# Cross-attention folded per sequence: context keys multiplied into Wq, context values into Wo, in one decoder layer on one core

## What was changed

The product of Wq with the keys, one 512 x 1232 matrix per sequence, is computed once and split into 16-bit halves, `mhi` and `mlo`; so is the product of the values with Wo, padded to ten tiles of 128 rows, the bias `bo` among them (`vhi`, `vlo`). In a turn the scores come straight from `xhi`, `xlo` and the first matrix. The probabilities are transposed in ten tiles of 128, split into `pthi` (ScalarE) and `ptlo` (VectorE), and multiplied with the second; the per-head product with the values is gone. The residual stays in place in eight slots, the loop over turns is unrolled, and the ternary rounding is done between the steps that make the matrices, with w2 loaded after w1 is done.

```diff
+            for w, (wt, got) in enumerate(((wk, "wk_in"), (wv, "wv_in"))):
+                pe.wait_ge(S[got], 16)
+                for g, (j0, nj) in enumerate(GROUPS):
+                    dst = opened(w * len(GROUPS) + g)
+                    for j in range(nj):
+                        for k in range(KC):
+                            mm = pe.matmul(dst[:, j * B * M_CTX:(j + 1) * B * M_CTX], wt[:, k, (j0 + j) * P:(j0 + j + 1) * P],
+                                           ctxT[:, :, k], start=(k == 0), stop=(k == KC - 1))
+                    mm.then_inc(S["unit_full"], 1)
+            pe.wait_ge(S["q_in"], 16)
             pe.wait_ge(S["const_set"], 6)
-            pe.wait_ge(S["kv_in"], 32)
-            pe.wait_ge(S["ctx_in"], 16)
+            for j in range(PAIRS):
+                dst = opened(KV_UNITS + j)
+                for k in range(KD):
+                    tr = pe.transpose(dst[:, k * P:(k + 1) * P], wq[:, k, j * P:(j + 1) * P], ident[:, :])
+                tr.then_inc(S["unit_full"], 1)
+            pe.wait_ge(S["q_turned"], Q_UNITS)
+            for k in range(KD):
+                for g, (j0, nj) in enumerate(GROUPS):
+                    u = M_FIRST + (k * len(GROUPS) + g) * 2
+                    dst = [opened(u), opened(u + 1)]
+                    pe.wait_ge(S["kv_put"], kv_puts(g))
+                    for j in range(nj):
+                        for s in range(2):
+                            mm = pe.matmul(dst[s][:, j * B * M_CTX:(j + 1) * B * M_CTX], wqT[s * HD:(s + 1) * HD, j0 + j, k * P:(k + 1) * P],
+                                           KT[s * HD:(s + 1) * HD, j0 + j].rearrange("p b m -> p (b m)"), start=True, stop=True)
+                    mm.then_inc(S["unit_full"], 2)
+            pe.wait_ge(S["o_in"], 16)
...
+                for t in range(NT):
+                    dst = opened(M_FIRST + M_UNITS + b * NT + t)
+                    mine = pairs_of(t)
+                    for j in mine:
+                        at = STRIP[j] + t * P - j * 2 * M_CTX
+                        mm = pe.matmul(dst[:, :], VS[:, b, at:at + P], wo[:, j, :], start=(j == mine[0]), stop=(j == mine[-1] and t < NT - 1))
+                    if t == NT - 1:
+                        mm = pe.matmul(dst[:, :], one_hot, bo_row, start=False, stop=True)
+                    mm.then_inc(S["unit_full"], 1)
+                pe.wait_ge(S["absum"], 2 * b + 2)
+                pe.matmul(bank[7][:, 2 * b:2 * b + 2], ones[:, :], asum[:, 2 * b:2 * b + 2], start=True, stop=True).then_inc(S["abs_all"], 1)
...
+                for part in range(2):
+                    if live(m, 2):
+                        if part == 0:
+                            pe.wait_ge(S["p_done"], c2 + 1)
+                            if c2 >= 1:
+                                pe.wait_ge(S["ptlo"], c2 * 3)
+                        else:
+                            pe.wait_ge(S["ptlo"], c2 * 3 + 1)
+                        for g in ((0, 1), (2,))[part]:
+                            t0, nt, at = PROBS[g]
+                            for i in range(nt):
+                                t = t0 + i
+                                tr = pe.transpose(bank[3 + at][:, i * P:(i + 1) * P], pr[:, c2 % 2, t * P:(t + 1) * P], ident[:, :])
+                            tr.then_inc(S["ptT"], 1)
...
+                    for h0, nh in HEADS_OF:
+                        cols = slice(h0 * M_CTX, (h0 + nh) * M_CTX)
+                        mm = split_matmul(pe, bank[h0 // 6][:, 0:nh * M_CTX], lambda k: xhi[:, k, :], lambda k: xlo[:, k, :],
+                                          lambda k: mhi[:, k, b, cols], lambda k: mlo[:, k, b, cols], KD)
+                    mm.then_inc(S["sc_full"], 1)
...
+                    pe.wait_ge(S["ptlo"], c2 * 3 + 3)
+                    if c2 >= 1:
+                        pe.wait_ge(S["cst"], (c2 - 1) * CH["cst"] + 1)
+                    split_matmul(pe, bank[7][:, :], lambda t: pthi[:, t, :], lambda t: ptlo[:, t, :],
+                                 lambda t: vhi[:, b, t, :], lambda t: vlo[:, b, t, :], NT).then_inc(S["wo_full"], 1)
...
+            for v in range(M_UNITS):
+                fused_hi(v)
+            magnitudes(0, w1_cols, "w1_in")
+            for v in range(M_UNITS, M_UNITS + NT + 4):
+                fused_hi(v)
+            ternary(0, w1_cols)
+            for v in range(M_UNITS + NT + 4, M_UNITS + V_UNITS):
+                fused_hi(v)
+            magnitudes(1, w2_cols, "w2_in")
+            ternary(1, w2_cols)
...
+            def probs_hi(ch, g):
+                t0, nt, at = PROBS[g]
+                act.wait_ge(S["ptT"], ch * 3 + g + 1)
+                if g == 0 and ch:
+                    act.wait_ge(S["wo_full"], ch)
+                act.activation(pthi[:, t0:t0 + nt, :], bank[3 + at][:, 0:nt * P].rearrange("p (k t) -> p k t", k=nt),
+                               ACT.Copy, scale=PSCALE).then_inc(S["pthi"], 1)
...
+                if live(m, 2):
+                    probs_hi(m - 2, 0)
+                    probs_hi(m - 2, 1)
...
+                    act.activation(pr[:, (m - 1) % 2, 0:CW], pr[:, (m - 1) % 2, 0:CW], ACT.Exp, scale=SCALE / CSCALE).then_inc(S["p_exp"], 1)
+                if live(m, 2):
+                    probs_hi(m - 2, 2)
...
+            for v in range(M_UNITS + NT):
+                fused_lo(v)
+            rounded(0)
+            for v in range(M_UNITS + NT, M_UNITS + V_UNITS):
+                fused_lo(v)
+            rounded(1)
...
+            def probs_lo(ch, g):
+                t0, nt, at = PROBS[g]
+                dve.wait_ge(S["pthi"], ch * 3 + g + 1)
+                dve.scalar_tensor_tensor(out=ptlo[:, t0:t0 + nt, :], in0=bank[3 + at][:, 0:nt * P].rearrange("p (k t) -> p k t", k=nt),
+                                         scalar=PSCALE, in1=pthi[:, t0:t0 + nt, :], op0=ALU.mult, op1=ALU.subtract).then_inc(S["ptlo"], 1)
...
                 if softmax:
                     dve.wait_ge(S["sc_full"], m)
                     for gr in range(3):
                         h0, nh, src = heads_of(gr)
                         dve.tensor_reduce(hm[:, h0:h0 + nh], src, AX.X, ALU.max).then_inc(S["pstep"], 1)
+                if attended:
+                    probs_lo(m - 2, 0)
+                    probs_lo(m - 2, 1)
                 if gelued:
                     if output:
                         dve.wait_ge(S["h2_set"], m - 5)
...
+                        dve.wait_ge(S["ptT"], (m - 2) * 3)
                     for gr in range(3):
                         h0, nh, src = heads_of(gr)
                         behind("pstep", m - 1, gr + 1)
                         dve.tensor_tensor(part[:, h0 * M_CTX:(h0 + nh) * M_CTX].rearrange("p (h m) -> p h m", h=nh), src,
                                           hm[:, h0:h0 + nh].unsqueeze(2).broadcast_to([P, nh, M_CTX]), ALU.subtract).then_inc(S["p_sub"], 1)
+                if attended:
+                    probs_lo(m - 2, 2)
                 if gelued:
                     hidden(2)
                     hidden(3)
 
-                if live(0, age, cc):
+                if live(m, 0):
                     dve.wait_ge(S["xhi"], m + 1)
-                    dve.tensor_tensor(xlo[:, :, :].rearrange("p k t -> p (k t)"), bank[2][:, :],
-                                      xhi[:, :, :].rearrange("p k t -> p (k t)"), ALU.subtract).then_inc(S["xlo"], 1)
-
-                if attended:
-                    for gr in range(2):
-                        dve.wait_ge(S["ohi"], (m - 2) * 2 + gr + 1)
-                        dve.tensor_tensor(olo[:, gr * 4:gr * 4 + 4, :].rearrange("p h t -> p (h t)"), bank[3 + gr][:, :],
-                                          ohi[:, gr * 4:gr * 4 + 4, :].rearrange("p h t -> p (h t)"), ALU.subtract).then_inc(S["olo"], 1)
+                    dve.tensor_tensor(xlo.rearrange("p k t -> p (k t)"), bank[2][:, :],
+                                      xhi.rearrange("p k t -> p (k t)"), ALU.subtract).then_inc(S["xlo"], 1)
 
...
+                    row = x[:, (m - 2) % SLOTS, :]
                     dve.wait_ge(S["wo_full"], m - 1)
-                    dve.wait_ge(S["x1b_set"], m - 1)
-                    if not isinstance(m, int) or m >= 4:
-                        dve.wait_ge(S["x2b_set"], m - 3)
-                    dve.scalar_tensor_tensor(out=x2[:, cc % 2, :], in0=bank[7][:, :], scalar=1 / WSCALE, in1=x1b[:, (c - 2) % NC, :],
+                    dve.scalar_tensor_tensor(out=row, in0=bank[7][:, :], scalar=1 / (CSCALE * PSCALE), in1=row,
                                              op0=ALU.mult, op1=ALU.add).then_inc(S["cst"], 1)
```

More of the change, by code:

```diff
@@ L1006 @@
 KF = DF // P
-PW = 2 * M_CTX
-PER_BANK = 3
+CW = H * M_CTX
+NT = -(-CW // P)
+PRW = NT * P
+ONE = CW
+GROUPS = ((0, 3), (3, 3), (6, 2))
 SCALE = HD ** -0.5
+CSCALE = 64.0
+PSCALE = 256.0
 MAGIC = 1.5 * 2.0 ** 23
@@ L1013, with strip_starts @@
 LAST = 6
+SLOTS = 8
+HEADS_OF = ((0, 6), (6, 6), (12, 4))
+PROBS = ((0, 4, 0), (4, 4, 1), (8, 2, 0))
+def strip_starts():
+    starts = [0]
```

(204 more changed lines are left out.)

275 lines of the change are left out of this document (111 added, 164 removed).

## What the kernel has to compute

```python
NUM_HEADS, HEAD_DIM, Q_DIM, KV_DIM, INNER = 16, 64, 512, 256, 1024   # M = 77 context rows
qh = (q @ Wq).reshape(B, N, NUM_HEADS, HEAD_DIM).transpose(0, 2, 1, 3)
kh = (kv @ Wk).reshape(B, M, NUM_HEADS, HEAD_DIM).transpose(0, 2, 1, 3)
vh = (kv @ Wv).reshape(B, M, NUM_HEADS, HEAD_DIM).transpose(0, 2, 1, 3)
scores = jnp.einsum('bhnd,bhmd->bhnm', qh, kh) * scale
attn = jax.nn.softmax(scores, axis=-1)
out = jnp.einsum('bhnm,bhmd->bhnd', attn, vh).transpose(0, 2, 1, 3).reshape(B, N, INNER)
return out @ Wo + bo
...
h = layernorm(x, ln1_g, ln1_b)
h = bitlinear(h, w1, b1)            # 512 -> 2048, 8-bit rows, ternary weights
h = jax.nn.gelu(h, approximate=False)
h = layernorm(h, ln2_g, ln2_b)
h = bitlinear(h, w2, b2)            # 2048 -> 512
...
x = _layernorm(x + _L0_attn_ref(x, ...))      # mixer
x = _layernorm(x + _L0_xattn_ref(x, ctx, ...))
x = _layernorm(x + _L0_ffn_ref(x, ...))
```

## Baseline

| What | Time |
|---|---|
| median of three runs | 2838.97 us |
| span of the profiled execution | 2839.7 us |
| TensorE matmuls busy, of that span | 2633.7 us (93%) |
| VectorE busy | 2213.0 us (78%) |
| ScalarE busy | 1725.4 us (61%) |
| GpSimd busy | 927.2 us (33%) |
| 1860.00 to 1920.00 us, the setup: TensorE busy in each 10 us | 10.00, 10.00, 2.58, 0.59, 0.00, 4.62 us |
| 2130.00 to 2700.00 us, the turns: TensorE, VectorE, ScalarE, GpSimd busy of 570 us | 551.89, 466.70, 407.53, 362.24 us |
| granted TensorE clock, 2130.00 to 2700.00 us, share of full speed | 0.99 |
| granted TensorE clock, 1890.00 to 1920.00 us | 0.50 |
| one `Exp` over a chunk's 1232 probabilities, ScalarE | 1236 ns |
| one 128x512 copy out of PSUM, ScalarE | about 0.6 us |

### One profiled run, no edit

One profiled execution on the slowest core, in us unless ns is written; L12 is line 12 of the kernel. 1 busy time (PEld: TensorE's weight loads), 2 busy tenths in 40 slices (PEclk: granted clock), 3 DMA queues, 4 the chain that ended last, 5 costly groups with the idle time before them and its releaser, 6 DMA issues. The chain is left out here.

```text
span 2839.7 us, 59139 instructions
## 1 busy us (share of the span) xinstructions
PE 2633.7 (93%) x18775; PEld 1742.1 (61%) x18836; DVE 2213.0 (78%) x4641; ACT 1725.4 (61%) x2330; POOL 927.2 (33%) x1153
## 2 busy tenths in 40 slices
PE   3999999999999999999999999938999999999974
PEld 1665666566566566566566566527667667666642
DVE  7886887887887787788688688644888878878875
ACT  6664665565566466466466466452777767767753
POOL 1221211221222222122122122102566656656654
PEclk7999999999999999999999999959999999999997
DMA  7000100100100100100100010070000000000000
GB/s 247 23 30 27 50 22 27 50 22 30 53 23 30 46 23 22 61 23 22 54 23 29 27 35 22 34 281 15 13 24 24 16 24 24 16 24 24 16 12 15
DMA packets 47540, 112.45 MB, mean 40 GB/s; under 512 B 5344, under 2 KB 5984, under 8 KB 46432
## 3 DMA queue, kind: packets, MB, share of 16 engines
q1 hardware_dynamic: 47328, 109.65, 11.3%
HBM read 92.60 MB, written 17.04 MB: 39 GB/s over the span
## 5 line engine op out<-in xcount | busy, mean ns | idle before, releaser
L722 DVE SCALAR_TENSOR_TENSOR m_xbc<-m_raw,m_cw,m_xbc 128x512 f32<-128x512 f32 x960 | 704.6, 748 | 125.3 <-ACT m_xbc L565 71.6
L152 PE MATMUL m_pj<-m_xhi,m_whi 128*128 128x512 f16 x1280 | 488.2, 381 | 16.4 <-DVE m_wlo L701 15.4
L152 PE MATMUL m_pj<-m_xlo,m_whi 128*128 128x512 f16 x1280 | 487.7, 381 | 0.0
L152 PE MATMUL m_pj<-m_xhi,m_wlo 128*128 128x512 f16 x1280 | 487.6, 381 | 0.0
L564 ACT ACTIVATE m_raw<-m_pj 128x512 f32<-128x512 f32 x320 | 191.3, 598 | 272.2 <-PE m_pj L152 271.7
L281 POOL COPY m_tails<-m_raw 128x3 f32 (+1 forms) x320 | 125.1, 391 | 634.2 <-ACT m_xbc L565 628.5
L571 ACT ACTIVATE m_xbc<-m_xbc 128x512 f32<-128x512 f32 x320 | 202.1, 632 | 177.4 <-DVE m_xbc L722 176.8
L565 ACT ACTIVATE m_xbc<-m_pj,m_cb,m_cw 128x512 f32<-128x512 f32 x320 | 247.9, 775 | 0.0
L152 PEld LDWEIGHTS m_pj<-m_xhi,m_whi 128*128 (+1 forms) x1280 | 132.1, 103 | 142.7 <-DVE m_wlo L701 15.8
L152 PEld LDWEIGHTS m_pj<-m_xhi,m_wlo 128*128 (+1 forms) x1280 | 125.8, 98 | 153.0 <-issue 3.3
L152 PEld LDWEIGHTS m_pj<-m_xlo,m_whi 128*128 (+1 forms) x1280 | 125.9, 98 | 125.8 <-issue 2.8
(11 more groups left out here) (266 smaller groups left out, 6320.5 us busy)
## 6 DMA issues: line engine op xcount, KB each, us to landing
m_cumB<-cums SPq DMA_DIRECT2D x64, 512.0 KB, 3.7
m_xin<-in_x SPq DMA_DIRECT2D x8, 1024.0 KB, 6.2
m_decG<-in_x SPq DMA_DIRECT2D x8, 1024.0 KB, 5.4
a_big<-x SPq DMA_DIRECT2D x32, 256.0 KB, 2.7
out<-a_ob SPq DMA_DIRECT2D x32, 256.0 KB, 2.0
m_ybuf<-in_winT SPq DMA_DIRECT2D x6, 1024.0 KB, 5.5
m_xbc<-in_winT SPq DMA_DIRECT2D x6, 1024.0 KB, 5.8
a_big<-in_w1T SPq DMA_DIRECT2D x2, 2048.0 KB, 20.1
```

What stands on the lines that cost most here:

```text
L152: mm = eng.matmul(out, a(k), b(k), start=(k == 0 and a is (xhi_ if swap else whi_) and b is (whi_ if swap else xhi_)), stop=(k == n - 1 an ...
L722: dve.scalar_tensor_tensor(out=acc, in0=raw[slot][:, k:k + T], scalar=cw[:, bass.ds(ch, 1), k], in1=acc, op0=ALU.mult, op1=ALU.add).then_i ...
```

## Measured

The edit cost 9.7% of the run time.

The changed kernel takes 3116.03 us (median, 3115.31 to 3117.38); the kernel before took 2839.28 us on the same chip. The ratio is 1.0973, with a 95% interval of 1.0958 to 1.0989: slower by 277 us.

A forecast was written before the change was run, and what follows sets the result against it. A turn was taken as two nearly full halves in series, VectorE's and TensorE's; 2 us plus 2.0 us more made about 29.9 us, 125 us over 31 turns, plus 50 us of setup: 3010 us, range 2960 to 3060 us.

The forecast's parts named there:

- The direction: Whole kernel: slower by over 0.2%, chance 0.90, because both nearly full halves of a turn get added work.
- The step that failed: VectorE's half grows by some 3 us, less 1 us of slack: From the residual to `xlo`: three `ptlo` steps and a wait for ScalarE's copy add 3 us, net 2 us a turn.
- the 125 us forecast: Growth over 31 turns, each 4.1 us longer at about 29.9 us in place of 25.84 us.
- The slack of 1.0 us: Gap between the end of `xlo` and TensorE's next queries, taken to absorb 1.0 us of VectorE's 3 us growth.
- TensorE's half, 2.0 us more by the columns to multiply: Scores 6.2 us and Wo 6.5 us a turn, together 2.0 us more than queries and Wo before.
- The setup, 50 us: Before the first turn: 36 more fp32 matmuls, over 1.1 us each, and later w2 loading delay it by 50 us.
- The way to the other side: Rival: VectorE's half hides behind TensorE, a turn takes 22.7 us, the kernel about 2795 us; faster was given 0.08.

## Looking back

### Why the prediction was right in its direction and wrong in its size

The main cause: GpSimd's 2048-wide multiplication begins at the moment at which VectorE would normalise the attended row, and VectorE's step is held until it ends. The step takes 142.6 us over 32 chunks where it took 17.5 us, 125 of the 277 us by which the kernel got slower. The rest is about 120 us of turns that are longer for the reasons that the prediction gave, and a setup longer by 29.9 us. With a single wait put back, so that GpSimd lets the step go first, it fell to 0.55 us again and the kernel from 3116.03 to 3035.61 us; with that wait, and the third ScalarE copy of the transposed probabilities moved ahead of the softmax's `Exp`, it took 2941.15 us, against 3088.92 us with the moved copy alone. The same order of GpSimd's work, put into the kernel before, made that one 2999.59 us.

- **The direction.** The prediction said slower with a chance of 0.90, because a turn is a loop of two halves, VectorE's from the residual to `xlo` (the low half of the next chunk, for which TensorE waits) and TensorE's from there to Wo, and the change lengthens both. That holds. With that wait put back and VectorE's three steps for the low half of the probabilities left out, most turns took 27.40 us, near the 27.5 us that the two halves give, although TensorE had idle time.
- **The step that failed: VectorE's half grows by some 3 us, less 1 us of slack.** Its own terms were right: of the three new steps for the low half of the probabilities, the first two took 1.19 us, the third 0.34 us and its wait for the ScalarE copy behind `Exp` 1.57 us, 3.1 us together. Missing was the normalisation of the attended row, taken over unseen at 0.55 us. Moving GpSimd's addition of b2 into the next turn looked like a change off the path; it removed the wait that had kept GpSimd's wide operation behind VectorE's step. That is 4.16 us in each of 30 turns. A steady turn took 34.30 us and not 29.9; 3116 us lies above the range of 2960 to 3060 us. Apart from the hold-up, the 31 turn lengths grew by 231.6 - 27 x 4.16 = about 119 us by subtraction, near the 125 us forecast. With the wait put back alone they grew by 162 us, mostly because the clock then stood lower when the scores began (last section).
- **The sign that was there before.** The trace of the kernel before already has two such steps. In its last turns GpSimd has no normalised row to wait for, and VectorE's normalisation of the output, an operation of the same kind and shape that takes 0.52 us in most turns, takes 4.72 us beside the multiplication:

```profile
2809.47 4.72 DVE L1613 TENSOR_SCALAR a_ob<-a_ob,a_mvf,a_rsf 128x512 f32<-128x512 f32 x1 [0.67 <-POOL a_rsf L1179]
...
2809.40 4.51 POOL L1187 TENSOR_TENSOR a_big<-a_big,a_g 128x2048 f32<-128x2048 f32 x1
```

- **The slack of 1.0 us.** The prediction let that much of VectorE's growth vanish in the gap between `xlo` and TensorE's next step. It came out right in size, but from two places: 0.47 us of an old wait for the high half of x went, and the distance from `xlo` to the scores shrank from 0.97 to 0.43 us. In the kernel before it could not be used for a longer normalisation: with the same hold-up there, a turn grew by at least 5.1 us.
- **TensorE's half, 2.0 us more by the columns to multiply.** Measured 2.2 us: scores 0.69, the feed-forward product 0.21, Wo 1.30.
- **The turn adds up.** Hold-up, new steps and their wait, less the slack, plus TensorE's half: 4.16 + 1.19 + 1.57 + 0.34 - 0.47 - 0.54 + 2.20 = 8.45 us of the 8.46 us that were measured.
- **The setup, 50 us.** It was 29.9 us. The fp32 matmuls of 512 columns were priced at 1.1 us from a stretch at a granted clock of 0.80 in the mean; in the new setup the clock was 1.00, and 17 of them took 14.86 us, 0.87 us each. Over the 36 that were priced this is 8 of the 20 us; where the rest went stays open. The end of the kernel behind the last `xlo`, not priced, grew by 14.5 us, nearly all of it three held steps: with the wait put back alone it lasted 146.5 us, as before (146.7).
- **The way to the other side.** The prediction's strongest rival was that VectorE's half would hide behind TensorE after all, and a turn shrink to 22.7 us. That did not come: VectorE's wait for Wo grew from 0.91 to 3.36 us a turn and TensorE's idle time with it, which is how two halves in series look.

The hold-up hits this form and not all of VectorE. A reduction over 1232 probabilities took 1.43 us in the kernel before, in the middle of a GpSimd operation of 4.55 us over 2048 columns, and 1.43 us in the changed kernel with none beside it. The Trainium skill, "SBUF — State Buffer", section "Who interferes with whom", says that VectorE and GpSimd share a pair of SBUF ports under an exclusive lock, that a `tensor_scalar` can run in a mode that takes it, and that the later of the two then waits for the whole instruction. The trace agrees: GpSimd started 0.06 us earlier, and the step took 4.71 us where it takes 0.55 us alone. That it is this lock, and not another resource, was not tried.

### What to carry to other kernels

A wait that looks like mere bookkeeping can be what keeps two engines' operations apart. Whoever moves work within one engine's queue should look at what that engine will do next instead, and whether a short step of another engine on the critical path starts at that moment; here one wait more made the kernel 80 to 148 us faster. The profile shows the hold-up as no wait but as the step's own busy time, so a step that takes 4.71 us in one place and 0.55 us in another is the sign to look for. And removing TensorE work from a half that another engine leads saved nothing here: it turned into idle time, and behind some of the idle time the matmuls ran at the lower clock.

### What the runs showed of the hardware that was not expected

The granted clock made two edits worth more together than apart. The wait alone gave 80 us and the early copy alone 27 us, both 175 us. In the changed kernel TensorE idled 5.15 us in one piece, the granted clock fell to 0.50, and it was back at 1.00 before the scores. With the wait alone the idle time came in pieces of 2.1, 1.0, 0.9 and 2.7 us, the clock stood at 0.50 when the scores began, and they took 7.6 us in place of 6.3. With both edits it fell earlier, over transposes and the first feed-forward product, and the scores ran at 1.00 again. The Trainium skill, "TensorE: Matmul & The Clock Gate", section "HAM oscillation — how this bites in real kernels", describes a loop whose matmuls start at half clock after each round's idle gap. The trace agrees for the gap of 5.15 us; behind a gap of 2.11 us in the same turn the clock stayed at 1.00.
